# A last stretch in an order of its own: the five last samples of a two-layer attention kernel on one core

### What does this kernel compute?

```python
# layer 0: cross attention on ctx; xq, xkv are layer norms, scaled and shifted by cond
x = x + attend(xq @ Wq, xkv @ Wk, xkv @ Wv) @ Wp
# layer 1: self attention, gated;  layer 2: cross attention on ctx
x = x + g_sa * (attend(xm @ qw, xm @ kw, xm @ vw) @ sa_proj_w)
x = x + attend(ln(x) @ q_w, ctx @ k_w, ctx @ v_w) @ ca_proj_w
# MLP: 256 -> 1024 -> 256
h = gelu(xm2 @ fc1_w + fc1_b)
x = x + g_ff * (h @ fc2_w + fc2_b)
```

### What does the change do?

The slots from `TAIL` = 193 on are taken out of the loops of TensorE, VectorE and ScalarE, and their tasks are written out one by one. SP and POOL keep their loops, but the functions that place the tasks move some of them to later slots. Work and instructions stay the same.

- Placement: phase a of sample 61 in layer 2 moves by two slots, phases c, d, n and a of sample 62 in layer 2 by one or two. fc1 and fc2 of samples 59 to 63 get slots of their own. `SPLIT` is 59.
- Tiles: layer 2 of sample 63 uses `qp[0]`, `kp[0]` and `v[0]`, the tiles of layer 0 (`tile_of`). fc2 of samples 61, 62 and 63 writes to banks 0, 1 and 2 of `ps_x` (`fc2_of`), for which it waits for the last exponentials.
- SP: the store and reload of the maximum of sample 62, layer 2, come behind the pads of sample 63, layer 2.

```diff
-SLOTS = STEP * (B - 1) + 18
+SLOTS = STEP * (B - 1) + 19
+TAIL = STEP * (B - 2) + 7
+LATER = {(5, B - 3, 2): TAIL + 7, (2, B - 2, 2): TAIL + 6, (3, B - 2, 2): TAIL + 8, (4, B - 2, 2): TAIL + 9,
+         (5, B - 2, 2): TAIL + 10}
...
-SPLIT = B - 3
+SPLIT = B - 5
...
+        def tile_of(n, l):
+            return 0 if (n, l) == (B - 1, 2) else l
+        def fc2_of(n):
+            return Y2[:, D:2 * D] if n < B - 3 else ps_x[:, (n - B + 3) * 512:(n - B + 3) * 512 + D]
...
+                if slot == TAIL + 7:
+                    store_max(TAIL + 6, *task_c(TAIL + 6))
+                    pad_max(TAIL + 6, *task_c(TAIL + 6))
```

ScalarE, behind three slots that keep the order of the loop (but for one gelu):

```diff
+            exps(TAIL + 3, B - 3, 2)
+            attention_copy(TAIL + 3, B - 3, 2)
+            exps(TAIL + 4, B - 1, 1)
+            attention_copy(TAIL + 4, B - 1, 1)
+            kq_copy(TAIL + 4, B - 2, 2)
+            gelu(B - 4, 0)
+            gelu(B - 4, 1)
+            kq_copy(TAIL + 7, B - 1, 2)
+            transposed_copy(TAIL + 7, B - 3, 2)
+            exps(TAIL + 8, B - 2, 2)
+            attention_copy(TAIL + 8, B - 2, 2)
+            exps(TAIL + 9, B - 1, 2)
+            attention_copy(TAIL + 9, B - 1, 2)
+            gelu(B - 3, 0)
+            gelu(B - 3, 1)
+            transposed_copy(TAIL + 10, B - 2, 2)
+            gelu(B - 2, 0)
+            gelu(B - 2, 1)
+            transposed_copy(TAIL + 11, B - 1, 2)
+            gelu(B - 1, 0)
+            gelu(B - 1, 1)
```

VectorE (`layer_max` is row_max and transpose_max, `layer_norm` residual and normalize, `result` gate_y and finish):

```diff
+            layer_max(TAIL, B - 2, 1)
+            layer_norm(TAIL, B - 3, 1)
+            divide(TAIL, B - 1, 0)
+            transposed_copy(TAIL, B - 3)
+            finish(B - 6)
...
+            layer_max(TAIL + 2, B - 3, 2)
+            layer_norm(TAIL + 2, B - 4, 2)
+            layer_max(TAIL + 3, B - 1, 1)
+            v_copy(TAIL + 2, B - 1, 1)
+            divide(TAIL + 2, B - 2, 1)
+            layer_norm(TAIL + 3, B - 2, 1)
...
+            divide(TAIL + 4, B - 3, 2)
+            v_copy(TAIL + 4, B - 2, 2)
+            dve.wait_ge(o_ready[2], B - 2)
+            divide(TAIL + 5, B - 1, 1)
+            layer_norm(TAIL + 6, B - 1, 1)
+            transposed_copy(TAIL + 6, B - 1)
+            layer_max(TAIL + 6, B - 2, 2)
+            layer_norm(TAIL + 7, B - 3, 2)
+            v_copy(TAIL + 7, B - 1, 2)
+            layer_max(TAIL + 8, B - 1, 2)
+            result(B - 4)
+            divide(TAIL + 9, B - 2, 2)
+            layer_norm(TAIL + 10, B - 2, 2)
+            divide(TAIL + 10, B - 1, 2)
+            layer_norm(TAIL + 11, B - 1, 2)
...
```

TensorE, whole:

```diff
+            scores(TAIL, B - 2, 1)
+            project_out(TAIL, B - 3, 1)
+            fc1(TAIL, B - 5, 0)
+            scores_transposed(TAIL, B - 4, 2)
+            fc1(TAIL, B - 5, 1)
+            transpose_x(TAIL, B - 3, 1)
+            attend(TAIL, B - 4, 2)
+            project_out(TAIL + 1, B - 1, 0)
+            project_kq(TAIL + 1, B - 3, 2)
+            project_v(TAIL + 1, B - 3, 2)
+            scores_transposed(TAIL + 1, B - 2, 1)
+            transpose_x(TAIL + 1, B - 1, 0)
+            attend(TAIL + 1, B - 2, 1)
+            project_kq(TAIL + 2, B - 1, 1)
+            scores(TAIL + 2, B - 3, 2)
+            project_out(TAIL + 2, B - 4, 2)
+            fc2(TAIL + 1, B - 5, 0, 0, MT)
+            project_v(TAIL + 2, B - 1, 1)
+            scores(TAIL + 3, B - 1, 1)
+            transpose_x(TAIL + 2, B - 4, 2)
+            scores_transposed(TAIL + 3, B - 3, 2)
+            fc2(TAIL + 2, B - 5, 1, 0, MT)
+            attend(TAIL + 3, B - 3, 2)
+            project_out(TAIL + 3, B - 2, 1)
+            scores_transposed(TAIL + 4, B - 1, 1)
+            transpose_x(TAIL + 3, B - 2, 1)
+            attend(TAIL + 4, B - 1, 1)
+            project_kq(TAIL + 4, B - 2, 2)
+            project_v(TAIL + 4, B - 2, 2)
+            fc1(TAIL + 5, B - 4, 0)
+            fc1(TAIL + 5, B - 4, 1)
+            project_out(TAIL + 6, B - 1, 1)
+            scores(TAIL + 6, B - 2, 2)
+            transpose_x(TAIL + 6, B - 1, 1)
+            project_kq(TAIL + 7, B - 1, 2)
+            fc2(TAIL + 6, B - 4, 0, 0, MT)
+            project_out(TAIL + 7, B - 3, 2)
+            project_v(TAIL + 7, B - 1, 2)
+            scores(TAIL + 8, B - 1, 2)
+            transpose_x(TAIL + 7, B - 3, 2)
+            fc2(TAIL + 7, B - 4, 1, 0, MT)
+            scores_transposed(TAIL + 8, B - 2, 2)
+            attend(TAIL + 8, B - 2, 2)
+            scores_transposed(TAIL + 9, B - 1, 2)
+            fc1(TAIL + 9, B - 3, 0)
+            attend(TAIL + 9, B - 1, 2)
+            fc1(TAIL + 9, B - 3, 1)
+            project_out(TAIL + 10, B - 2, 2)
+            transpose_x(TAIL + 10, B - 2, 2)
+            fc2(TAIL + 10, B - 3, 0, 0, MT)
+            project_out(TAIL + 11, B - 1, 2)
+            fc2(TAIL + 10, B - 3, 1, 0, MT)
+            fc1(TAIL + 11, B - 2, 0)
+            fc1(TAIL + 11, B - 2, 1)
+            transpose_x(TAIL + 11, B - 1, 2)
+            fc1(TAIL + 13, B - 1, 0)
+            fc2(TAIL + 12, B - 2, 0, 0, MT)
+            fc2(TAIL + 12, B - 2, 1, 0, MT)
+            fc1(TAIL + 13, B - 1, 1)
+            fc2(TAIL + 14, B - 1, 0, 0, MT)
+            fc2(TAIL + 14, B - 1, 1, 0, MT)
```

More of the change, by code:

```diff
@@ L67, in layered @@
         n, off = divmod(slot - first - PERIOD * l, STEP)
-        if off == 0 and 0 <= n < B:
+        if off == 0 and 0 <= n < B and (first, n, l) not in LATER:
+            return n, l
+    for (phase, n, l), later in LATER.items():
+        if phase == first and later == slot:
             return n, l
@@ L99, in task_a, with of_mlp @@
     return layered(5, slot)
+def of_mlp(p, slot, later):
+    n = single(p, slot)
+    return later.get(slot) if n is None or n in later.values() else n
 def task_fc1(slot):
-    return single(16, slot)
+    return of_mlp(16, slot, LATER_FC1)
 def task_fc2(slot):
-    return single(17, slot)
+    return of_mlp(17, slot, LATER_FC2)
 def task_fc2_end(slot):
[L112 to L116, removed]
+    return of_mlp(18, slot, LATER_FC2_END)
 def task_y(slot):
-    n = single(17, slot)
-    if n is not None and n >= SPLIT:
-        return n
     n = single(19, slot)
-    return n if n is not None and n < SPLIT else None
+    return n if n is not None and n < SPLIT else LATER_FC2_END.get(slot)
 def by_token(slots, slot):
@@ L396, in pad_q @@
                 sp.wait_ge(q_copied[l], n + 1)
-                after(sp, st_done[l], n)
-                dst, src = qp[l], q32[slot % 2]
+                if tile_of(n, l) == l:
+                    after(sp, st_done[l], n)
+                else:
+                    sp.wait_ge(st_done[0], B)
+                dst, src = qp[tile_of(n, l)], q32[slot % 2]
                 sp.dma_start(dst[:, 0:KT, :].bitcast(F32), src[:, :, :]).then_inc(q_padded[l], 16)
@@ L689, in gelu @@
                 last_op.then_inc((gelu_a_done, gelu_done)[half], 1)
-            for slot in range(SLOTS):
+            for slot in range(TAIL):
                 if task_n(slot):
@@ L707, in _ @@
                     transposed_copy(slot, *task_a(slot))
+            for slot in range(TAIL, TAIL + 3):
+                attention_copy(slot - 1, *task_n(slot))
+                if task_b(slot):
+                    kq_copy(slot, *task_b(slot))
+                if task_d(slot):
+                    exps(slot, *task_d(slot))
+                if slot == TAIL:
+                    gelu(B - 5, 0)
+                    gelu(B - 5, 1)
+                else:
+                    transposed_copy(slot, *task_a(slot))
+            exps(TAIL + 3, B - 3, 2)
[19 more added lines that the diff above has]
+            gelu(B - 1, 1)
         @block.vector
@@ L931, in y2_free @@
                 for s in range(slot - 1, -1, -1):
-                    if task_fc2_end(s) is not None:
+                    if task_fc2_end(s) is not None and task_fc2_end(s) < B - 3:
                         return pe.wait_ge(y_gated, task_fc2_end(s) + 1)
```

70 lines of the change are left out of this document (51 added, 19 removed).

### What did one profiled run look like?

One profiled execution on the slowest core, in us unless ns is written; L12 is line 12 of the kernel. 1 busy time (PEld: TensorE's weight loads), 2 busy tenths in 40 slices (PEclk: granted clock), 3 DMA queues, 4 the chain that ended last, 5 costly groups with the idle time before them and its releaser, 6 DMA issues.

```text
span 1887.3 us, 63325 instructions
## 1 busy us (share of the span) xinstructions
PE 1819.3 (96%) x24542; PEld 1611.4 (85%) x24542; DVE 1437.9 (76%) x2525; ACT 1273.0 (67%) x2687; POOL 961.3 (51%) x1525
## 2 busy tenths in 40 slices
PE   5689999999999999999999999999999999999986
PEld 5568888888888888888888888888888888888875
DVE  3577877878788887887788778888878888878652
ACT  2357767777777776777777677677777777767652
POOL 2256556555555655655555565565555555555211
PEclk8799999999999999999999999999999999999988
DMA  6354444444444444444444344444444444443210
GB/s 218 109 142 133 127 119 130 129 117 128 130 115 131 131 128 122 128 126 119 129 131 126 114 136 127 123 129 130 114 128 132 125 122 129 130 119 115 85 42 26
DMA packets 201624, 230.83 MB, mean 122 GB/s; under 512 B 55460, under 2 KB 176228, under 8 KB 201200
## 3 DMA queue, kind: packets, MB, share of 16 engines
q1 hardware_dynamic: 174256, 164.46, 28.4%
q0 software_dynamic: 27072, 62.31, 11.9%
HBM read 92.69 MB, written 12.76 MB: 56 GB/s over the span
## 4 chain that ended last, share of the span: by engine, by line
PE 93%; DVE 2%; issue 1%; DMA 1%; ACT 1%; POOL 0%; SPq 0%; ACTq 0%; DVEq 0%
PE ps_y L962 20%; PE ps_y L1039 13%; PE ps_y L1049 13%; PE ps_x L995 11%; PE ps_y L1023 10%; PE ps_y L983 9%; PE ps_y L976 8%; PE ps_x L947 6%; PE ps_y L1012 2%; DVE nm L784 1%; DVE rsum L776 0%; DMA qp<-q 0%; POOL rstd L522 0%; DMA o_sum<-att 0%; DVE stats L811 0%
## 5 line engine op out<-in xcount | busy, mean ns | idle before, releaser
L784 DVE TENSOR_REDUCE nm<-ps_x 128x16 f32<-128x2048 f32 x192 | 440.2, 2292 | 164.9 <-PE ps_x L947 164.9
L669 ACT ACTIVATE prob<-ps_x 128x1024 f32<-128x1024 f32 x384 | 372.3, 1022 | 263.3 <-PE ps_x L995 263.3
L776 DVE RECIPROCAL rsum<-o_sum 128x256 f32<-128x256 f32 x192 | 335.0, 1745 | 22.5 <-DMA o_sum<-att 22.5
L578 POOL DMA_DIRECT2D o_sum<-att x192 | 109.3, 569 | 375.3 <-ACT o_sum L679 374.6
L661 ACT ACTIVATE q<-ps_y,cols 128x128 f32<-128x128 f32 x384 | 120.3, 364 | 231.6 <-PE ps_y L962 231.6
L1049 PE MATMUL ps_y<-w_fc,hT 128*128 128x128 f32 x2048 | 271.4, 281 | 3.2 <-DVE v L833 1.8
L1039 PE MATMUL ps_y<-mlpT,w_fc 128*128 128x128 f32 x2048 | 263.7, 284 | 0.9 <-ACT mlpT L617 0.9
L1049 PEld LDWEIGHTS ps_y<-w_fc,hT 128*128 128x128 f32 x2048 | 242.8, 191 | 19.0 <-issue 2.7
L1039 PEld LDWEIGHTS ps_y<-mlpT,w_fc 128*128 128x128 f32 x2048 | 246.3, 197 | 9.2 <-ACT mlpT L617 1.3
L522 POOL TENSOR_TENSOR rstd<-ve,eps_pow 128x1 f32<-128x1 f32 x192 | 108.0, 563 | 284.8 <-DVE ve L815 284.5
L995 PEld LDWEIGHTS ps_x<-qp,kp 17*128 17x128 f32 x6144 | 192.1, 189 | 71.3 <-issue 71.3
(11 more groups left out here) (97 smaller groups left out, 2989.2 us busy)
## 6 DMA issues: line engine op xcount, KB each, us to landing
gate<-gates_scratch SPq DMA_DIRECT2D x64, 512.0 KB, 4.0
qp<-q SPq DMA_DIRECT2D x192, 128.0 KB, 2.1
kp<-k SPq DMA_DIRECT2D x192, 128.0 KB, 2.4
o_sum<-att POOLq DMA_DIRECT2D x384, 64.0 KB, 1.8
qp<-q SPq DMA_DIRECT2D x192, 112.0 KB, 2.3
kp<-k SPq DMA_DIRECT2D x192, 112.0 KB, 2.2
in_rows<-in_scratch POOLq DMA_DIRECT2D x118, 128.0 KB, 3.2
x_in<-in_x SPq DMA_DIRECT2D x64, 128.0 KB, 2.2
```

The costliest lines, as they stand in the source:

```text
L669: nc.scalar.activation(prob[:, :, 2 * e:2 * e + 2, :], x_of[:, :, 2 * e:2 * e + 2, :], ACT.Exp, scale=SCALE).then_inc(done[l], 1)
L776: nc.vector.reciprocal(flat(rsum[:, :, :]), o_and_sum[:, 1, :]).then_inc(sum_inverted[l], 1)
L784: nc.vector.tensor_reduce(nm[slot % 2][:, 0:H].rearrange("p (c g) -> p g c", g=G), x_of, AX.X, ALU.max, negate=True).then_inc(max_done[l], 1)
```

### How long did it take before?

| what | us |
|---|---|
| median of three runs | 1890.27 |
| the profiled execution | 1889.04 |
| its span, first to last instruction | 1887.3 |
| TensorE (PE) busy | 1819.3 |
| VectorE (DVE) busy | 1437.9 |
| ScalarE (ACT) busy | 1273.0 |
| GpSimd (POOL) busy | 961.3 |

### What was predicted before the run?

TensorE, busy 96% of the span, bounds the kernel; only its waits and low-clock stretches in the tail can give. Walked span 1873.6 + 9.5 for clock falls + 1.7 around the span = 1884.8 us; range 1877.5 to 1890.0.

### Did it help?

The edit hardly moved the run time (-0.29%).

The changed kernel took 1885.47 us (median of 12 runs, 1881.24 to 1889.23) beside 1891.43 for the kernel before on the same chip: a ratio of 0.9971 [0.996, 0.9982]. The profiled execution took 1885.0, its span is 1883.2. The forecast was 1884.8.

A forecast was written before the change was run, and what follows sets the result against it.

The forecast's parts named there:

- The walk at the full clock: Tail from slot 193, step by step with the clock held: last matmul at 1870.4, span 1873.6, a gain of 13.7 us.
- Five by 1.9 is 9.5: Clock falls beside tail waits: five falls, each costing 1.9 us, take back 9.5 us.
- the 1.4: Second slot: TensorE's wait of 1.4 us at 1789 for sample 62's exponentials, near the limit for a clock fall but not counted.
- the pair near the scores of (63, 2): Layer 2 of 63: two waits close together, 1.2 and 1.1 us, near the limit for a fall but not counted.
- the slower rival: From the 1.4 wait at 1789 on, the clock falls at seven waits, 3.37 us each: 1898.9 us; chance 0.11.
- The change removes no waiting; all its gain is the slow clock's: Tail: waits of 21 us in the new order against 20.3 before, so the 13.7 us gain is all clock.
- The start, 4.9 us: Slot 193: fc1(59) fills the 1.54 wait before the transposed scores of 60; wait and slow stretch go, about 4.9 us.
- Layer 1 of 63: Sample 63 from its scores at 1798.7, through waits of 2.1 and 2.1, to project_out(63, 1) at 1818.4 and project_kq(63, 2) at 1823.4.
- The POOL queue: Layer 1 of 63: attention 61's move stands behind 62's last addition, lands at 1813.6; 63's division ends 1.2 late.
- SP's queue: 63's pads ahead of 62's maximum store and reload: maximum at 1832.5, a microsecond before 63's row maximum; costs nothing.
- fc2(59) is queued behind that wait and can't fill it: Layer 1 of 63: fc2(59) stands behind the 2.1 us wait before the transposed scores of 61, so cannot fill it.
- The end: After project_out(63, 2): 10 us more TensorE products than before, waits of 1.8 and 1.2, last matmul at 1870.4.

The follow-up runs named there:

- number 3: Changed kernel plus 4 to 10 useless matmuls (result unread) in each of seven TensorE waits of the tail; 1878.81 us, ratio to before 0.9938.
- number 5: Kernel before plus useless matmuls (result unread) in seven tail waits and two more, around the scores of (61, 2); 1881.54 us, ratio to before 0.9953.
- Number 11: number 10 plus 4 to 10 useless matmuls (result unread) in each of eight waits; 1878.17 us, ratio to before 0.9937.
- number 2: Changed kernel with the start undone: transposed scores of 60 ahead of the first half of fc1(59) again; 1890.01 us, ratio to before 0.9992.
- number 1: Kernel before with only the first half of fc1(59) moved ahead of the transposed scores of 60; 1892.0 us, ratio to before 1.0004.
- number 7: Changed kernel with halves of fc2(59), fc2(60), fc1(61) and the transpose of 61 moved into or near waits; 1891.63 us, ratio to before 1.002.
- number 10: Changed kernel with number 7's moves, last transpose and its copy earlier, copies of 63's values and project_v(63, 2) earlier; 1881.39 us, ratio to before 0.9953.

### Why was the prediction right or wrong, step by step?

**The walk at the full clock: right, shown by number 3.** It is the run in which the walk's condition, a held clock, is met. From the first scores of slot 193, in us:

| step | walk | number 3 | changed |
|---|---|---|---|
| project_out(63, 0) | 8.8 | 8.7 | 8.7 |
| project_kq(63, 1) | 17.0 | 16.7 | 17.1 |
| project_out(63, 1) | 43.5 | 43.5 | 47.8 |
| project_kq(63, 2) | 48.5 | 48.5 | 52.7 |
| scores(63, 2) | 55.3 | 55.4 | 61.2 |
| project_out(63, 2) | 74.5 | 74.3 | 83.9 |
| end of the span | 98.7 | 98.4 | 107.9 |

The rows of number 3's timeline that this rests on:

```profile
1778.63 0.67 PE L1058 MATMUL ps_x<-kp,qp 16*128 16x128 f32 x16
...
1787.30 1.10 PE L1094 MATMUL ps_y<-w_o,oT 128*128 128x256 f32 x4 [0.85 <-DVE xT L887]
...
1795.37 1.16 PE L1073 MATMUL ps_y<-xT,w_q 128*128 128x128 f32 x8
...
1822.16 1.03 PE L1094 MATMUL ps_y<-w_o,oT 128*128 128x256 f32 x4
...
1827.10 1.16 PE L1073 MATMUL ps_y<-xT,w_q 128*128 128x128 f32 x8 [0.52 <-DVE xT L887]
...
1833.99 0.67 PE L1058 MATMUL ps_x<-kp,qp 16*128 16x128 f32 x16 [0.21 <-issue]
...
1852.95 1.13 PE L1094 MATMUL ps_y<-w_o,oT 128*128 128x256 f32 x4
```

One sum of the walk is off: the waits that it names add up to 20.0 and not 21, and its own times agree with that (1870.4 - 1774.9 - 75.4 = 20.1). Number 3 has 19.9. The forecast used the times and is not touched.

**"Five by 1.9 is 9.5": right in the sum, by two errors that cancel.** The price of a fall was about right (1.83). The changed kernel is 107.9 - 98.7 = 9.2 us behind the walk, but six falls, not five, took 11.0. The difference is lent by the waits, which the prediction left out: a slowed TensorE reaches the next wait later and waits less there, 18.4 instead of 20.1. That the sum came so near is to that extent luck. Nor were the falls all at the waits counted. The four over 1.8 had one each (2.12, 1.82, 2.35 and 2.49 measured, for 2.1, 2.1, 2.6 and 2.8). But the 1.4 (1.21) brought one as well, the pair near the scores of (63, 2) (1.32, 1.23) another, and the 1.8 behind fc1(62) (1.71) none. The kernel in the section cited from the Trainium skill ("TensorE: Matmul & The Clock Gate", "HAM oscillation — how this bites in real kernels") waits some 3 to 5 us each time; the prediction carried it over to waits of 1.2 to 2.8. Here six of the eight from 1.21 up ahead of the last one have a fall, so the trace bears this out in most places, but at 1.83 each and not at the 3.37 on which the slower rival was built.

**"The change removes no waiting; all its gain is the slow clock's": wrong.** This step failed. It set the new order's waits at the full clock, 21 (20.1 by its own times), beside the old order's at a clock that falls, 20.3. Like for like it is 19.9 against 24.1 (numbers 3 and 5). The profiled tails are 4.5 us apart; the order makes 4.2 of that, and the clock costs the old order 9.7 (109.2 - 99.5) and the new one 9.5 (104.8 - 95.3). By the medians the order makes 2.7 of 6.0. Between these the share stays open, as the profiles are single runs; that the order's share is not zero is shown by both, by the medians with little to spare. Number 11, the new order with a held clock too, is 3.4 under number 5.

**The start, 4.9 us: 2.5 to 4.5 in this order, nothing by itself.** The changed kernel is 4.5 slower without it by the medians and 2.5 by the tail (number 2), the kernel before no faster with it (number 1). The step counted the stretch at the low clock that it removes, at the 6.8 us that it had in one profile, not the one that comes up elsewhere.

**Layer 1 of 63: the mechanism right, the time 4.3 late.** The POOL queue acts as forecast. POOL's timeline of the changed kernel shows the addition for 62 directly ahead of the move of 61:

```profile
1813.13 0.73 POOL L555 TENSOR_TENSOR xb<-xres,rows 128x256 f32<-128x256 f32 x1 [0.59 <-DVE hn L880]
1813.80 0.57 POOL L604 DMA_DIRECT2D o_sum<-att  x1
```

But project_out(63, 1) has no wait of its own any more: TensorE itself is late, by the three stretches from 1790.6, 1804.2 and 1814.5 on. The prediction priced the falls in one lump and left 63's steps at the full clock.

**SP's queue: nothing, as forecast.** The transposed scores of 62 at 1839.79 wait 0.44 for VectorE's row maximum, not for the reload of 62's maximum that was moved behind 63's pads.

**"fc2(59) is queued behind that wait and can't fill it": true of the order, and half of the reason.** Putting it ahead alone (number 7) made it wait itself; with the copy of the values moved too (number 10) it fills the wait, and 1.23 of the 2.12 moves on to the attend behind.

**The end: right.** project_out(63, 2) at 1859.24 lies in the band named, 1850 to 1860, and 20.9 us are left behind it to the last matmul, waits included. The waits of 1.8 and 1.2 are 1.71 and 1.23. The gate product that reads `ps_x` takes 0.42 us, as the normalization of as many elements does (0.41), so the 0 taken for it stands.

### What carries over to other kernels?

Walk a new order at the full clock, and walk the old one so too, before saying what waits an order removes: waits and low clock cover each other and don't add. Before a product is moved into a wait, follow its own hand-overs, down to what stands ahead of the releasing copy on the other engine; here that decided between a ratio of 1.001 and one of 0.9953. Where a stretch must wait, products that do nothing may be worth more than a better order, and they also show what the clock costs.

### What did the hardware show that was not expected?

- Work that does nothing made both orders faster: 12.2 us of useless products cut the changed tail by 9.5 us (6.7 by the medians), 16.8 us cut that of before by 9.8.
- A wait alone doesn't tell whether the clock falls. It fell beside 1.21 and 1.23 and not beside 1.71 in one run, and beside the same wait of 1.19 it stayed in the kernel before and fell in number 1. The wait of 1.54 had a stretch of 6.8 us beside it in the kernel before and one of 3.4 in number 2. Why is not settled.
- Being busy didn't bring it back soon. In number 7 TensorE was busy for 16.63 of 20.5 us and the clock was 0.50 throughout, as this window shows:

```profile
1808.40:1828.90 20.50, 16.63 (x161) 13.67 (x162) 8.18 (x15) 6.06 (x9) 3.22 (x6) 0.50 0.05 16
```
